# High and low parts of the stationary operands interleaved element by element in one tile

### What is the reference?

```python
def conv(x, a, eps, W, b):
    ax = a @ x                                  # (4096,4096) @ (4096,128)
    h = ax + (1.0 + eps[0]) * ax
    for i in range(3):
        h = jax.nn.relu(h @ W[i].T + b[i])
    return h

out1 = conv(x,  adj, eps1, W1, b1)
out2 = conv(x2, adj, eps2, W2, b2)
merged = jnp.concatenate((out1, out2), axis=1) @ Wm.T + bm
return layernorm(x + merged)                    # f32 throughout
```

### What was edited?

The tiles `x_hi` and `x_lo` become one tile `x_split` with a last axis of 2, and `w_hi` and `w_lo` become `w_split` in the same way. Element by element, the high part lies next to the low part. The old names become views of the new tiles with 8 bytes from one element to the next, where it was 4. All instructions, their order, sizes and semaphores stay as they are; those that write the parts (the rounding and the subtraction), the subtraction that reads the high part, and the weight loads of TensorE use the views. The moving operands are not touched.

```diff
-        x_hi = sb("x_hi", [P, 2, T * D], F32R)
-        x_lo = sb("x_lo", [P, 2, T * D], F32R)
+        x_split = sb("x_split", [P, 2, T * D, 2], F32R)
...
-        w_hi = sb("w_hi", [P, NW, D], F32R)
-        w_lo = sb("w_lo", [P, NW, D], F32R)
+        w_split = sb("w_split", [P, NW, D, 2], F32R)
...
+
+        x_hi, x_lo = x_split[:, :, :, 0], x_split[:, :, :, 1]
+        w_hi, w_lo = w_split[:, :, :, 0], w_split[:, :, :, 1]
```

### What does the profiler show before the change?

The page is one execution under the profiler, slowest core; times in us unless marked ns, Lnnn a source line. Parts: engine busy times, 40 slices in busy tenths (PEclk is TensorE's granted clock), DMA queues, the critical chain, the costliest instruction groups (busy, mean ns, idle before and its releaser), DMA issues.

```text
span 409.7 us, 5182 instructions
## 1 busy us (share of the span) xinstructions
PE 401.8 (98%) x1781; PEld 331.4 (81%) x1781; DVE 257.3 (63%) x410; ACT 202.2 (49%) x247; POOL 15.0 (4%) x24
## 2 busy tenths in 40 slices
PE   7999999999999999999999999999999999999994
PEld 5888888888888888888888888888888888888883
DVE  3988776368563876619666296644866368663364
ACT  4875654456444554446443464435654355344122
POOL 1005300000000000000000000000000000000000
PEclk9999999999999999999999999999999999999998
DMA  7998685238543485435844268441864438641000
GB/s 268 392 412 317 213 282 176 104 117 315 160 156 105 164 294 174 154 102 175 288 132 154 95 224 262 154 154 51 289 206 156 142 100 289 201 154 51 2 26 26
DMA packets 23033, 74.12 MB, mean 181 GB/s; under 512 B 2608, under 2 KB 4016, under 8 KB 23024
## 3 DMA queue, kind: packets, MB, share of 16 engines
q1 hardware_dynamic: 21744, 71.51, 51.3%
q0 software_dynamic: 560, 1.84, 1.2%
q10 hardware_dynamic: 720, 0.66, 0.5%
HBM read 71.90 MB, written 2.10 MB: 181 GB/s over the span
## 4 chain that ended last, share of the span: by engine, by line
PE 96%; DMA 2%; DVE 1%; ACTq 0%; ACT 0%; issue 0%; DVEq 0%
PE acc L317 27%; PE acc L316 27%; PE acc L315 27%; PE mlp L343 2%; PE mlp L342 2%; PE mlp L341 2%; DMA x_in<-x 2%; PE merged L343 1%; PE merged L342 1%; PE merged L341 1%; PE turned L356 1%; PE acc L328 1%; PE acc L331 1%; PE acc L335 1%; PE spare L370 0%; ACTq L210 0%
## 5 line engine op out<-in xcount | busy, mean ns | idle before, releaser
L315 PE MATMUL acc<-a_hi,x_hi 128*128 128x512 f32 x496 | 193.6, 390 | 0.0
L317 PE MATMUL acc<-a_lo,x_hi 128*128 128x512 f32 x496 | 193.1, 389 | 0.0
L316 PE MATMUL acc<-a_hi,x_lo 128*128 128x512 f32 x496 | 193.0, 389 | 0.0
L602 DVE TENSOR_TENSOR a_lo<-a_in,a_hi 128x1024 fp32r<-128x1024 f32 x124 | 151.7, 1237 | 57.1 <-ACT a_hi L463 55.6
L463 ACT CAST a_hi<-a_in 128x1024 fp32r<-128x1024 f32 x124 | 128.0, 1049 | 30.6 <-DMA a_in<-adj_t 29.4
L317 PEld LDWEIGHTS acc<-a_lo,x_hi 128*128 128x128 f32 x496 | 93.1, 188 | 19.4
L316 PEld LDWEIGHTS acc<-a_hi,x_lo 128*128 128x128 f32 x496 | 93.1, 188 | 19.2
L315 PEld LDWEIGHTS acc<-a_hi,x_hi 128*128 128x128 f32 x496 | 93.1, 188 | 19.1
L483 ACT ACTIVATE h<-mlp,params_sb 128x512 f32<-128x512 f32 x44 | 30.4, 691 | 87.6 <-PE mlp L343 87.6
L607 DVE CAST h_hi<-h 128x512 fp32r<-128x512 f32 x59 | 25.1, 426 | 59.9 <-ACT h L483 52.9
L611 DVE TENSOR_TENSOR h_lo<-h,h_hi 128x512 fp32r<-128x512 f32 x59 | 40.9, 693 | 2.0
(11 more groups left out here) (78 smaller groups left out, 169.1 us busy)
## 6 DMA issues: line engine op xcount, KB each, us to landing
a_in<-adj_t SPq DMA_DIRECT2D x124, 512.0 KB, 4.0
a_in<-adj_t SPq DMA_DIRECT2D x8, 256.0 KB, 5.8
out<-normed POOLq DMA_DIRECT2D x7, 256.0 KB, 3.9
x_sb<-x SPq DMA_DIRECT2D x6, 256.0 KB, 5.9
x_in<-x SPq DMA_DIRECT2D x6, 256.0 KB, 5.7
w_in<-wts SPq DMA_DIRECT2D x1, 512.0 KB, 6.9
x_sb<-x ACTq DMA_DIRECT2D x2, 128.0 KB, 4.6
x_in<-x ACTq DMA_DIRECT2D x2, 128.0 KB, 5.3
```

Source lines behind the costliest of these rows:

```text
L315: nc.tensor.matmul(acc[b][:, :], xh, ah, start=(t == 0), stop=False)
L316: nc.tensor.matmul(acc[b][:, :], xl, ah, start=False, stop=False)
L317: last = nc.tensor.matmul(acc[b][:, :], xh, al, start=False, stop=(t == T - 1))
L602: nc.vector.tensor_tensor(a_lo[:, s, :], a_in[:, g % LOADS, :], a_hi[:, s, :].bitcast(F32), ALU.subtract).then_inc(a_lo_ready, 1)
```

### How fast was the old version?

| | |
|---|---|
| time, median of 2 runs | 410.76 us (410.46 to 411.06) |
| profiled execution, its own time | 411.39 us |
| its span in the profile | 409.7 us |
| TensorE matmul (PE) busy | 401.8 us, 98%, 1781 matmuls |
| TensorE weight load (PEld) busy | 331.4 us, 81%, 1781 loads |
| VectorE (DVE) busy | 257.3 us, 63% |
| ScalarE (ACT) busy | 202.2 us, 49% |
| GpSimd (POOL) busy | 15.0 us, 4% |
| mean share of the DMA engines' time in 160 to 260 us | 0.52 |

### What happened to the run time?

The edit cost 2.7% of the run time.

The changed kernel takes 422.1 us (422.01 to 422.18, 2 runs) where the kernel before takes 410.76: the ratio is 1.0271, 95% interval 1.0254 to 1.0288. It is 11.3 us slower. The span of the profiled execution goes from 409.7 to 420.3 us, the granted clock stays at 0.997 on the mean, and the instructions are as many as before (5182).

The account below looks back on a forecast made before the run. The prediction took TensorE's matmul stream to bound the kernel, with strided loads hidden under matmuls at no cost. It added 0 to 0.4 us for the split at the start to 410.8 us, forecasting 411.0 us.

Parts of the forecast that it names:

- TensorE sets the time, and only the address pattern of the loads changes on its path: Whole kernel: TensorE is busy 401.8 of 409.7 us; counts, sizes, moving operands and waits stay, nearly every load's addresses change.
- As long as a load stays under some 227 ns, nothing on the path moves: Steady matmul stream: a 188 ns load fits under the matmul before it with about 40 ns to spare.
- Some slack for the stride is likely, as a transpose's load takes 49 ns less: Weight loads: a transpose's 128-column load shows 139 ns, others 188, so byte rate isn't the limit and a stride likely fits.
- The prediction's rival: Weight loads: columns read at half pace, load 286 ns, spacing up 59 ns, kernel 511 us; three in ten including lesser forms.
- The strided split costs 0 to 0.4 us at the start: Start of kernel: first VectorE rounding may gain 0.14 us, two or three later operations as much; GpSimd's weight split has slack.
- The sum: Whole kernel: 410.8 us plus 0 to 0.4 us, forecast 411.0 us.
- The three chances in ten: Chance given to columns of weight loads being read at half pace, kernel 511 us, together with lesser forms of that.
- lesser forms: Weight loads: slowdowns smaller than half-pace reading, given no size, included in the three chances in ten.

### Why was the prediction wrong?

The main cause: TensorE reads the 128 columns of each stationary operand with 8 bytes from one to the next instead of 4, and in a stream of 512-column matmuls each such load sets the next start back by 6.6 ns (227 to 233 ns); 1713 loads make 11.3 us, the whole way from 410.8 to 422.1 us. With high and low parts still in one tile, but in contiguous blocks of 128, the kernel took 411.18 us, so it is the step and not the shared tile; with one of the two x matrices interleaved it took 416.51, about half of the loss for 768 of the 1713 loads. Why a load of this length delays a 512-column matmul at all stays open, as is said below.

Step by step:

- **"TensorE sets the time, and only the address pattern of the loads changes on its path": right.** In the 100 us from 160 us on, TensorE was busy throughout in both kernels, with 447 matmuls before and 434 after, at a granted clock of 1.00 (2.4 GHz) in both.
- **"As long as a load stays under some 227 ns, nothing on the path moves": this is the step that failed.** The load went from 188 to 195 ns, far under 227, and the distance still grew by 6.6 ns. The prediction read the 40 ns between the end of a load and the start of the next one as slack. They are not. In series of bare matmuls (32 alike in a row, put where TensorE has nothing else to do), with contiguous columns, the distance fell to 174 ns with 384 moving columns, under the 188 that a load shows; and with every third or fourth element, loads that show 253 and 310 ns came every 235 ns under 512 columns. So the length that a load shows has no limit at 227 ns, and the gap after it doesn't tell what a longer load costs.
- **"Some slack for the stride is likely, as a transpose's load takes 49 ns less": half right, on a wrong ground.** A transpose's load shows 139 ns and not 188, but it doesn't come faster for that: in the kernel before, four transposes took 0.60 us with 0.27 us each, so they started 0.11 us apart. Loads one after the other, with only 128 moving columns, came every 110 ns with contiguous columns (step 1), every 117.8 with every second element (step 2) and every 234 with every fourth (step 4). A step of 2 is nearly free for the load itself, but not wholly. The prediction's rival, that the columns are read at half the pace and the kernel takes 511 us, was not true of step 2; it was of step 4.
- **"The strided split costs 0 to 0.4 us at the start": nothing of it showed in the time.** The first rounding took 0.29 us again and the subtraction 0.43; ScalarE's roundings grew from 618 to 661 ns for 512 elements, in the shade of TensorE. The first matmul came 0.03 us later.
- **The sum and the chances.** The sum, 410.8 + 0 to 0.4 us, put the price of a strided load at nothing; it was 6.6 ns. The rows had no strided load, so there was no number for this price, and a load price of only some nanoseconds, times 1713, was not worked out as a case of its own. The three chances in ten went to the half pace, 59 ns for each load, and to "lesser forms" of it that had no size.

The Trainium skill, "SBUF — State Buffer", section "Door 1: The DMA port swizzle", says that SBUF is read in lines of 16 bytes, that two hits on a line are needed to reach full bandwidth, and that fp32 may therefore be read with a stride of up to 4 at no cost. By that section the changed kernel would have taken the 410.8 us of before (an estimate, with no price for any load). The bare loads agree with two hits as the border (step 2: 117.8 ns, step 4: 234 ns against 110), but not with a free stride: step 2 cost 7.8 ns of a bare load and 6.6 ns of each 512-column matmul, and step 4 doubled the load. The measurement decides.

What stays open is why a load that is longer by 7 ns shows in the distance of 512-column matmuls and not in that of shorter ones. The price of step 2 was 6.2 to 6.5 ns with 512 columns and between -1.8 and 0.6 with 480, 448, 416, 384 and 256. It didn't grow with the load either: with 512 columns steps 3 and 4 cost 8.4 and 8.1 ns, though their bare loads are 56 and 116 ns longer than those of step 2. Three explanations, that the load's reads hold up the moving reads, that the distance has a floor of 233 ns, and that a matmul waits only when it outlasts the load, were each at odds with the 480-column series. What a matmul took over its columns was low for contiguous loads with 512 columns (13.9 ns, against 16.9 with 480) and high for step 2 there (20.1 against 16.6), so part of the price may lie in how well the contiguous stream fits 512 columns; this was not tested. Other engines and transfers are ruled out, since both paces came with TensorE almost alone (227.2 and 233.4 ns).

### What carries over to other kernels?

Keep the stationary operands of TensorE contiguous along their columns: if two tensors are to share a tile, let them alternate in blocks of a whole operand, which cost nothing here (ratio 1.0003). Where TensorE sets the time, a few nanoseconds on each of 1700 weight loads are some per cent of it (11.3 of 410.8 us here). So work out how small a price for each instruction would matter before you put it at nothing, and don't take the idle time after a load for slack. If a stride can't be avoided, two elements are far better than four under short matmuls, where loads with step 4 came every 232 to 234 ns whatever the moving columns; under 512 columns the two differ little (233.4 and 235.0 ns).

### What did the runs show of the hardware?

- **Loads by steps.** Without long matmuls to hide them, loads of 128 four-byte columns came every 110, 117.8, 174 and 234 ns with steps 1, 2, 3 and 4 (step 3: (157.07 - 151.51) / 32, where the next matmul of the kernel started at 157.07 us). Steps 2, 3 and 4 touch 64, 96 and 128 pieces of 16 bytes: 1.8 ns for each piece in all three. Step 1 touches 32 and takes more than that, 3.4 ns for each, so something else sets the pace there, perhaps the number of columns; no run changed that number. The pieces aren't the whole account: step 8 touches as many as step 4, and under 512 columns it took 245 ns instead of 235.
- **A load's shown length is not its cost.** Under 512 columns a load showed 188, 193, 253 and 310 ns with steps 1, 2, 3 and 4. That is 75 to 79 ns more than the distance at which such loads could follow each other, 110, 117.8, 174 and 234 ns.
- **The pace of a strided load and the clock.** Loads with step 4 kept their 234 ns when the granted clock fell from 1.00 (2.4 GHz) to 0.50 (1.2 GHz) in the middle of a series of 128-column matmuls.
- **What a matmul takes over its columns.** It changed with the number of columns even where the step stayed the same: from 13.0 to 16.9 ns with step 1 (256 and 480 columns) and from 13.3 to 20.1 ns with step 2 (416 and 512 columns).
